# Sorted two-expert FFN: classes padded to 128 rows instead of 256, and one wait for each GpSimd DMA

**Profiler page.** One profiled execution on the slowest core, in us unless ns is written; L12 is line 12 of the kernel. 1 busy time (PEld: TensorE's weight loads), 2 busy tenths in 40 slices (PEclk: granted clock), 3 DMA queues, 4 the chain that ended last, 5 costly groups with the idle time before them and its releaser, 6 DMA issues.

```text
span 747.9 us, 15474 instructions
## 1 busy us (share of the span) xinstructions
PE 603.7 (81%) x5193; PEld 481.8 (64%) x5193; DVE 453.8 (61%) x1008; ACT 319.7 (43%) x538; POOL 360.6 (48%) x439
## 2 busy tenths in 40 slices
PE   0297888799898889894799579789998788898892
PEld 0163767687677678692477436667776577787792
DVE  6865555465565565674775895545665456566572
ACT  2544544354343443550899101434443434344450
POOL 2134455565646556542016444455655465566632
PEclk9997989999999999997999879989999999999997
DMA  9990111111111111115303540111111111121210
GB/s 248 309 173 18 41 33 36 41 39 42 36 34 41 33 27 41 29 31 128 99 1 58 108 64 22 30 37 36 45 41 36 33 40 38 36 44 30 33 26 0
DMA packets 46425, 41.88 MB, mean 56 GB/s; under 512 B 6485, under 2 KB 39595, under 8 KB 46354
## 3 DMA queue, kind: packets, MB, share of 16 engines
q1 hardware_dynamic: 35378, 21.65, 13.2%
q0 software_dynamic: 9984, 18.81, 10.6%
q10 hardware_dynamic: 992, 0.44, 0.3%
HBM read 23.93 MB, written 18.74 MB: 57 GB/s over the span
## 4 chain that ended last, share of the span: by engine, by line
PE 58%; issue 11%; another core or an unknown queue 8%; ACT 8%; DVE 8%; DMA 3%; POOL 2%; SPq 1%; POOLq 0%; DVEq 0%; ACTq 0%
PE ps L735 14%; PE ps L717 8%; PE ps L719 8%; PE ps L737 8%; PE ps L718 7%; ACT hhi L559 3%; PE ps L699 3%; PE ps L798 2%; PE ps L799 2%; PE ps L753 2%; DVE hlo L971 2%; ACT xn L573 1%; SPq L342 1%; POOL G L457 1%
## 5 line engine op out<-in xcount | busy, mean ns | idle before, releaser
L971 DVE SCALAR_TENSOR_TENSOR hlo<-ps,hhi 128x1024 f16<-128x1024 f32 x156 | 190.9, 1224 | 199.8 <-ACT hhi L559 148.7
L559 ACT ACTIVATE hhi<-ps 128x1024 f16<-128x1024 f32 x156 | 159.0, 1022 | 287.5 <-remote 193.8
L735 PE MATMUL ps<-w2s,hhi 128*128 x1248 | 233.1, 277 | 16.1 <-issue 15.7
L737 PE MATMUL ps<-w2s,hlo 128*128 x1248 | 221.4, 222 | 17.9 <-issue 17.3
L457 POOL DMA_INDIRECT G<-rows,places x156 | 154.2, 988 | 117.8 <-DVE O L980 54.2
L717 PE MATMUL ps<-xhi,w1s 128*128 128x256 f16 x624 | 175.1, 281 | 22.5 <-DVE xlo L966 9.2
L719 PE MATMUL ps<-xhi,w1s 128*128 128x256 f16 x624 | 174.6, 280 | 4.5 <-issue 4.5
L718 PE MATMUL ps<-xlo,w1s 128*128 128x256 f16 x624 | 174.6, 280 | 3.5 <-issue 3.2
L735 PEld LDWEIGHTS ps<-w2s,hhi 128*128 128x128 f16 x1248 | 124.0, 99 | 39.5 <-issue 25.1
L737 PEld LDWEIGHTS ps<-w2s,hlo 128*128 128x128 f16 x1248 | 123.9, 99 | 24.8 <-issue 22.6
L464 POOL DMA_INDIRECT out<-O,places x78 | 78.5, 1006 | 79.4 <-DVE O L989 54.5
(11 more groups left out here) (217 smaller groups left out, 573.7 us busy)
## 6 DMA issues: line engine op xcount, KB each, us to landing
rows<-X SPq DMA_DIRECT2D x2, 2080.0 KB, 21.7
rows<-X SPq DMA_DIRECT2D x4, 1040.0 KB, 7.9
X<-in_L_attn_x SPq DMA_DIRECT2D x8, 512.0 KB, 7.6
X<-x1d SPq DMA_DIRECT2D x8, 512.0 KB, 7.5
G<-rows,places POOLq DMA_INDIRECT x156
w1r<-in_L_ffn_W SPq DMA_DIRECT2D x1, 2048.0 KB, 10.5
x1d<-O,places POOLq DMA_INDIRECT x78
out<-O,places POOLq DMA_INDIRECT x78
```

Of the source, the lines that this page charges most:

```text
L559: nc.scalar.activation(hhi[tile.k][e][:], H[e], ACT.Relu).then_inc(hi_done[e], 1)
L735: nc.tensor.matmul(Y[tile.k][:, s, :], hhi[tile.k][e][:, c, tok], w, start=first, stop=False, skip_group_check=True)
L737: ins = nc.tensor.matmul(Y[tile.k][:, s, 0:P], hlo[tile.k][e][:, c, tok], wh, start=False, stop=(e == 1 and c == CH - 1), skip_group_check ...
L971: v.scalar_tensor_tensor(out=hlo[tile.k][e][:], in0=H[e], scalar=0.0, in1=hhi[tile.k][e][:], op0=ALU.max, op1=ALU.subtract).then_inc(lo_do ...
```

**Old kernel.**

| what | value |
|---|---|
| median of 3 runs | 751.33 us |
| profiled execution, its time / its span | 749.66 us / 747.9 us |
| TensorE matmul busy | 603.7 us (81%), 5193 matmuls |
| VectorE busy | 453.8 us (61%) |
| ScalarE busy | 319.7 us (43%) |
| GpSimd busy | 360.6 us (48%) |
| mean granted TensorE clock | 0.944 |
| instruction queue q8 | 49 packets, 0.80 MB |

**Computes.**

```python
# x: 16 x 512 x 128 (8192 rows), D = 128, hidden 512, 8 experts, all float32
def ffn(x):                                   # x: layer-normed rows
    h = mod(int(x[:, 0] + x[:, 1]), 8)        # class of the row
    # each row takes experts h and h + 1 (mod 8), weight 1/2 each
    return sum over its two experts e of 0.5 * (relu(x @ W1[e] + b1[e]) @ W2[e] + b2[e])

x = x + 0.5 * ffn(layernorm(x))
x = x + attn(layernorm(x))                    # projections, a gated scan over time, projections
x = x + 0.5 * ffn(layernorm(x))
```

**Change tried.** The padding unit becomes 128 rows: 64 + 7 = 71 blocks a pass, held two to a tile in 36 tiles, the last with one block. The two blocks of a tile can belong to different classes, so four weight places are loaded for a tile instead of two, and layer 1 is done block by block: 48 matmuls of 128 columns a tile instead of 24 of 256. Layer 2's matmuls keep their shapes. GpSimd's four DMAs of a step each get a wait before them, and gathers run four tiles ahead instead of three.

```diff
-    NJ = N // FT + E - 1
-    NB = NJ * SUB
+    NB = N // P + E - 1
+    NJ = (NB + SUB - 1) // SUB
+    LAST = NB - (NJ - 1) * SUB
-    AHEAD, BEHIND = 3, 2
+    AHEAD, BEHIND = 4, 2
...
                 for j in range(NJ + BEHIND):
-                    tile, idx = Tile(r, j), places[:, j + AHEAD, :]
-                    if j + AHEAD < NJ:
-                        if j >= 1:
-                            pool.wait_ge(res_done, (tile + -1).done())
-                        gather(tile + AHEAD, idx)
+                    now, nxt, was = Tile(r, j), Tile(r, j + AHEAD), Tile(r, j - BEHIND)
                     if j >= BEHIND:
-                        pool.wait_ge(o_ready, (tile + -BEHIND).done())
-                        scatter(tile + -BEHIND, idx)
+                        pool.wait_ge(o_ready, was.done())
+                        scatter(was, 0)
+                    if now.valid():
+                        pool.wait_ge(lo_done[0], now.done())
+                    if j >= BEHIND and was.subs > 1:
+                        scatter(was, 1)
+                    if nxt.valid():
+                        pool.wait_ge(res_done, now.done())
+                        pool.wait_ge(hi_done[1], now.done())
+                        gather(nxt, 0)
+                        if nxt.subs > 1:
+                            pool.wait_ge(lo_done[1], now.done())
+                            gather(nxt, 1)
...
-                    for c in range(CH):
-                        hi = w1v[:, bass.ds(held[tile.j][e] + c * P, P)]
-                        lo = w1v[:, bass.ds(held[tile.j][e] + DFF + c * P, P)]
-                        o = H[e][:, c, :]
-                        nc.tensor.matmul(o, hi, xhi[tile.k][:], start=True, stop=False)
-                        nc.tensor.matmul(o, hi, xlo[tile.k][:], start=False, stop=False)
-                        ins = nc.tensor.matmul(o, lo, xhi[tile.k][:], start=False, stop=True)
+                    for s in range(tile.subs):
+                        at, tok = held[tile.j][2 * s + e], slice(s * P, (s + 1) * P)
+                        for c in range(CH):
+                            hi = w1v[:, bass.ds(at + c * P, P)]
+                            lo = w1v[:, bass.ds(at + DFF + c * P, P)]
+                            o = H[e][:, c, tok]
+                            nc.tensor.matmul(o, hi, xhi[tile.k][:, tok], start=True, stop=False)
+                            nc.tensor.matmul(o, hi, xlo[tile.k][:, tok], start=False, stop=False)
+                            ins = nc.tensor.matmul(o, lo, xhi[tile.k][:, tok], start=False, stop=True)
```

More of the change, by code:

```diff
@@ L49, in macaron_kernel @@
     assert NPAIR == 8
-    assert D == P and T == 4 * P and N // 2 >= 2048 and NJ % 2 == 1 and XC * P == 2 * T
+    assert D == P and T == 4 * P and N // 2 >= 2048 and LAST == 1 and XC * P == 2 * T
     x_t = x.rearrange("b (t p) d -> p (b t) d", p=P)
@@ L109, in macaron_kernel @@
         goff = sb("goff", [P, NT // GRP])
-        jstart_i = sb("jstart_i", [P, NJ + 1], I32)
-        jstart = sb("jstart", [P, NJ + 1])
+        jstart_i = sb("jstart_i", [P, NJ * SUB], I32)
+        jstart = sb("jstart", [P, NJ * SUB])
         cls_s = sb("cls_s", [P, NT])
@@ L129, in macaron_kernel @@
         s_f = sb("s_f", [P, NB])
[L130 to L136, removed]
+        places = sb("places", [P, NJ, 2 * SUB], I32)
+        tcmp = sb("tcmp", [P, NJ * SUB, E])
+        tcls = sb("tcls", [P, NJ * SUB])
+        tcl1 = sb("tcl1", [P, NJ * SUB])
+        tabf = sb("tabf", [P, 3, NJ * SUB])
+        tab_w = sb("tab_w", [P, NJ * SUB, 2], I32)
+        tab_b2 = sb("tab_b2", [P, NJ * SUB], I32)
         l_a = sb("l_a", [P, NT])
@@ L255, in of_slot @@
         def of_slot(k):
-            return (NJ - k + SLOTS - 1) // SLOTS
+            return sum(SUB if j < NJ - 1 else LAST for j in range(k, NJ, SLOTS))
         class Tile:
@@ L264, in __init__ @@
                 self.k, self.slot = j % 2, j % SLOTS
+                self.subs = SUB if j < NJ - 1 else LAST
+                self.cols = self.subs * P
             def __add__(self, n):
@@ L272, in moved @@
             def moved(self):
-                return 16 * SUB * (self.r * of_slot(self.slot) + self.j // SLOTS + 1)
+                return 16 * (self.r * of_slot(self.slot) + SUB * (self.j // SLOTS) + self.subs)
             def valid(self):
@@ L360, in _ @@
             for k in range(SLOTS):
-                sp.wait_ge(scat[k], 16 * SUB * of_slot(k))
+                sp.wait_ge(scat[k], 16 * of_slot(k))
             for c in range(NX):
@@ L370, in _ @@
             for k in range(SLOTS):
-                sp.wait_ge(scat[k], 2 * 16 * SUB * of_slot(k))
+                sp.wait_ge(scat[k], 2 * 16 * of_slot(k))
         @block.gpsimd
@@ L377, in _ @@
             nc.gpsimd.iota(tokid_i[:], [[0, NT // GRP], [P, GRP]], base=1, channel_multiplier=1)
-            nc.gpsimd.iota(jstart_i[:], [[FT, NJ + 1]], base=0, channel_multiplier=0).then_inc(const_pool, 1)
+            nc.gpsimd.iota(jstart_i[:], [[P, NJ * SUB]], base=0, channel_multiplier=0).then_inc(const_pool, 1)
             pool.wait_ge(const_dve, 2)
@@ L451, in _, with gather, scatter, early_gathers @@
                 dst = x1d if r == 0 else out.rearrange("b t d -> (b t) d")
[L454 to L467, removed]
+                def gather(tile, s):
+                    nc.gpsimd.indirect_dma_start(
+                        out=G[tile.slot][:, s, :], out_offset=None, in_=rows,
+                        in_offset=bass.IndirectOffsetOnAxis(ap=places[:, tile.j, s:s + 1], axis=0)).then_inc(gath[tile.slot], 16)
+                def scatter(tile, s):
+                    nc.gpsimd.indirect_dma_start(
+                        out=dst, out_offset=bass.IndirectOffsetOnAxis(ap=places[:, tile.j, SUB + s:SUB + s + 1], axis=0),
+                        in_=O[tile.slot][:, s, :], in_offset=None,
+                        bounds_check=N - 1, oob_is_err=False).then_inc(scat[tile.slot], 16)
+                def early_gathers():
+                    for m in range(AHEAD):
+                        for s in range(SUB):
+                            gather(Tile(r, m), s)
                 pool.wait_ge(route_ready, 1 + r)
@@ L471, in _ @@
                 pool.wait_ge(zero_row, 16)
-                for m in range(AHEAD):
-                    gather(Tile(r, m), places[:, m, :])
+                early_gathers()
                 pool.wait_ge(back_ready, 1 + r)
                 for j in range(NJ + BEHIND):
-                    tile, idx = Tile(r, j), places[:, j + AHEAD, :]
-                    if j + AHEAD < NJ:
-                        if j >= 1:
-                            pool.wait_ge(res_done, (tile + -1).done())
-                        gather(tile + AHEAD, idx)
-                    if j >= BEHIND:
-                        pool.wait_ge(o_ready, (tile + -BEHIND).done())
-                        scatter(tile + -BEHIND, idx)
+                    now, nxt, was = Tile(r, j), Tile(r, j + AHEAD), Tile(r, j - BEHIND)
+                    if j >= BEHIND:
+                        pool.wait_ge(o_ready, was.done())
[11 more added lines that the diff above has]
+                            gather(nxt, 1)
         @block.scalar
@@ L558, in high @@
                         act.wait_ge(y_ready, (tile + -2).done())
-                    nc.scalar.activation(hhi[tile.k][e][:], H[e], ACT.Relu).then_inc(hi_done[e], 1)
+                    nc.scalar.activation(hhi[tile.k][e][:, :, 0:tile.cols], H[e][:, :, 0:tile.cols], ACT.Relu).then_inc(hi_done[e], 1)
                 def x_high(tile):
@@ L564, in x_high @@
                         act.wait_ge(h_ready[1], (tile + -2).done())
-                    nc.scalar.activation(xhi[tile.k][:], XTP, ACT.Copy).then_inc(xhi_ready, 1)
+                    nc.scalar.activation(xhi[tile.k][:, 0:tile.cols], XTP[:, 0:tile.cols], ACT.Copy).then_inc(xhi_ready, 1)
                 def normalise(tile):
@@ L570, in normalise @@
                         act.wait_ge(xt_ready, (tile + -1).done())
-                    for s in range(SUB):
+                    for s in range(tile.subs):
                         g = G[tile.slot]
@@ L703, in ffn @@
             def ffn(r):
-                load, held = table(PE_E, tab_w[:].rearrange("p j e -> p (j e)"), 2, (E - 1) * WS), {}
+                load, held = table(PE_E, tab_w[:].rearrange("p j e -> p (j e)"), 2 * SUB, (E - 1) * WS), {}
                 w1v = w1s[:].rearrange("p e f -> p (e f)")
@@ L729, in layer2 @@
                     for c in range(CH):
[L730 to L733, removed]
+                        for s in range(tile.subs):
+                            at, tok = held[tile.j][2 * s + e], slice(s * P, (s + 1) * P)
+                            w = w2v[:, bass.ds(at + c * 2 * P, 2 * P)]
+                            wh = w2v[:, bass.ds(at + c * 2 * P, P)]
                             first = e == 0 and c == 0 and s == 0
@@ L751, in step @@
                             pe.wait_ge(xlo_ready, tile.done())
```

(42 more changed lines are left out.)

**Predicted.** TensorE's stream was taken to bound both FFN passes at 6.8 us a tile; 3.5 fewer tiles a pass, with no added layer 1 time, save 48 us: 703 us. Predicted 705 us, 668 to 742 in 8 of 10.

**After the run.** Change in run time: +1.2%.

The changed kernel took 761.55 us (median of 10 runs, 757.97 to 764.86), the kernel before beside it 753.43 us (10 runs): a ratio of 1.0119, 95% interval 1.0087 to 1.0151. A gain of about 48 us was forecast; the change lost about 1%. The kernel before does not take the same time in every session of runs: its medians were 753, 779, 757 and 786 us, those of the changed kernel 762, 761 and 768 us, and the ratio measured side by side was 1.012, 1.016 and once 0.982. So the net is near zero and its sign is weak; what is large and steady is that the forecast gain is missing. A ratio is taken from runs made side by side, without those over 1.5% slower than the fastest of their kernel, so it is not quite the quotient of the medians.

What follows compares the result with a forecast made beforehand.

Steps and rivals of the forecast that it cites:

- A gain of about 48 us: Both FFN passes: 3.5 fewer tiles a pass at 6.8 us a tile, 48 us less in two passes, giving 703 us.
- What bounds the passes: In the two FFN passes TensorE's stream sets the pace; VectorE, ScalarE and GpSimd each stay below the tile's time.
- the price of layer 1's split: Layer 1: same columns in twice as many matmuls, expected at 0.055 us each with no added time on the clean stream.
- The row in layer 2: Profile row taken as evidence: weight loads already start 0.06 us apart and overlap; a layer 2 pair costs about 0.165 us.
- The strongest way to slower: Weight loads of 0.10 us not overlapping at 128 columns: 2.1 us a tile, about 850 us; half of that, 780 us.
- The idea that stalls follow TensorE's longer instruction stream: With 82 matmuls a tile for 58, stalls grow from 51 to about 66 us a pass: 741 us.
- The gaps: Stalls inside runs of matmuls, 1.3 us a tile, falling into stretches where GpSimd starts DMA after DMA.
- That separate waits would halve them: Single waits before GpSimd's DMAs spread them and halve the stalls: 46 us more go, 655 us.
- Fewer tiles: Tiles a pass fall from 39 to 35.5; at 6.8 us a tile, 48 us less in two passes.

**Why the prediction was wrong.**

**What bounds the passes** was read rightly: TensorE's stream. The change made it longer per tile, from 6.9 to 8.0 us in the same stretch at the same granted clock of 0.97.

**The step that failed** is the price of layer 1's split: 48 matmuls of 128 columns were put at 0.055 us each, "no added time on the clean stream", because weight loads in layer 2 already start 0.06 us apart. They took 0.081 us on average outside gaps. Layer 1 was to fall from 104 to about 94 us a pass (1704 x 0.055 us) and rose to 136; the 42 us a pass, some 84 us in two, are more than the 48 us that 3.5 fewer tiles a pass were to bring. The row in layer 2 proved less than it was asked to: there a 128-column matmul alternates with one of 256 columns, and one address is worked out for four matmuls (624 address instructions for 2496 matmuls). What the sum left out is the price of the address instructions.

**The main cause, as runs show it:** each step of three matmuls in layer 1 takes its weights' addresses from registers and so has two address instructions besides three matmuls and three weight loads. In the traces one address instruction starts 0.124 us after the other, whether one or two matmuls stand between them and in the kernel before too: 0.248 us a step. At 256 columns the step needs 0.33 us for its columns and hides them; at 128 columns it needs 0.165 us and they do not fit: after a few steps at 0.17 us it settles at 0.24 to 0.25. With the weights at fixed places and all else as changed, a matmul fell from 0.081 to 0.058 us. In a pass with GpSimd's DMAs stopped, where gaps are about 6 us in both, register addresses took 251.9 us and fixed places 204.3 us: 47.6 us a pass. With layer 1 put back to 256 columns and the rest of the change kept, the kernel took 715.64 us beside 768.49 us for the changed kernel: 53 us, nearly the 56 us between the forecast (48 us less) and the result (8 us more).

**The strongest way to slower** was named as weight loads that do not overlap at 128 columns, 780 to 850 us. The place was right, the mechanism wrong: at fixed places as many loads ran at 0.058 us a matmul. The idea that stalls follow TensorE's longer instruction stream (741 us) was nearer, but put as longer gaps; the stream itself became slower, and the gaps shrank.

**The gaps** (the prediction's stalls) were put at 1.3 us a tile, 51 us a pass, rightly: the kernel before has 53.2 and 50.6 us. That separate waits would halve them, named as a possibility, did not come true. They shrank to 33.3 and 36.9 us, but the waits alone do not do that: with the same waits and a fast layer 1 they were 55 to 70 us, and in the kernel before with the new waits alone 58.5 and 60.7 us. They come with GpSimd's indirect DMAs (57.2 us in a pass with them, 6.4 us in the next without them). The prediction put them into stretches where GpSimd starts DMA after DMA; in the kernel before 49% of the gap time lies beside a running indirect DMA instruction, which is no more than the 55% of the passes in which one runs. The slower stream covered part of the gaps: beside the DMAs register addresses cost 26.7 us a pass (280.2 against 253.5), without them 47.6. In the two passes layer 1 took 62.9 us more than in the kernel before, layer 2 16.6 us less and the gaps 33.6 us less, which is why so large an error in layer 1 ended only about 1% above the kernel before.

**Fewer tiles** did bring about what the sum said. In one session, both with the new GpSimd order, the kernel took 762.43 us with 256-row padding and 717.52 us with 128-row padding and layer 1 at 256 columns: 44.9 us, where 48 were forecast.

What stays open: why the kernel before differs between sessions (753 to 786 us) while the changed one stays at 761 to 768. Its granted clock went along, 0.944 in the profiled execution of 749.66 us and 0.901 to 0.930 in the session of 786 us, and no run tells cause from effect. Open too: whether the new waits help with 128-row padding, and by what path GpSimd's DMAs bring the gaps. That every instruction of a step costs the same does not fit: 8 in 0.248 us would be 0.031 us each, so 6 would take 0.186, and the 6 of a step at fixed places took 0.167.

**What to carry to other kernels.**

Before a matmul is cut into narrower ones, count the address instructions for register operands in a step, and set their time (0.124 us each here) against the time of the columns; a wide matmul hides what a narrow one does not. Padding saved in rows can be paid for in instructions. A group of waits that is meant to spread DMAs only does so while none of its events is late; after one late event the DMAs ran in a burst again, 0.30 us apart.

**What the runs showed of the hardware.**

TensorE's instructions that work out an address from a register (FUSED_REGOPS in the trace, 0.046 us long) start 0.124 us apart at the median, in the kernel before and the changed one alike and whether two or four other instructions stand between. Two in a step of three matmuls of 128 columns made it 0.248 us; without them it took 0.167 us. The Trainium skill, "TensorE: Matmul & The Clock Gate", section "Wait — 56ns, not 53.3ns?", gives 55.6 ns from start to start for 128 columns at the full clock; the pass with GpSimd's DMAs stopped and fixed places agrees, 0.0563 us on average at a granted clock of 1.00. The changed kernel's 0.081 us is above it, and the granted clock (0.97 to 1.00 in the stretches shown) does not explain that.

GpSimd's indirect DMAs cost a fast TensorE stream more than a slow one (one run each): beside them a pass with fixed places took 253.5 us and without them 204.3, with register addresses 280.2 and 251.9.
